# Three 16-tile query buffers, ten more gathers ahead of the slot reuse, and gathers paced by their slots alone

## What was changed

`QA` becomes three buffers of 16 tiles in place of two of 32. It no longer reaches over the attention weights' place, so eight further gathers (`NAGAIN`) go there when the `LATE` tiles have been turned; X lends 16 tiles instead of 14, which takes one more store. The slots of G are first reused ten tiles later. The gathers that are left for the loop wait for their slot alone; the terms `evenly` and `n // 2 - LEAD` are gone. Since the result columns from tile 128 on cover the eight places, the first copies there wait until these tiles are turned, and the even groups of results alternate between two banks of PSUM so that the first of them can be copied later. VectorE's query parts of 16 tiles are no longer halved.

```diff
-NKEPT = 14
+NKEPT, NAGAIN = 16, 8
...
-QP = 32
+QP, NQP = 16, 3
...
-SECOND_AT = KH_W // 2 + QP * 128
+SECOND_AT = KH_W // 2 + 2 * QP * 128
...
+            if NFIRST <= n < NFIRST + NAGAIN:
+                return rows_of(LATE + n - NFIRST)
-            k = n - NSPARE if n < NFULL else (n - NFIRST) % NBUF
+            k = n - NSPARE if n < NFULL else (n - NFIRST - NAGAIN) % NBUF
             return G[:, k * D:(k + 1) * D]
...
         def last_in(n):
 
-            return n - NFIRST + NSPARE if n < NFIRST + NBUF else n - NBUF
+            if n < NFIRST + NAGAIN:
+                return LATE + n - NFIRST
+            return n - NFIRST - NAGAIN + NSPARE if n < NFIRST + NAGAIN + NBUF else n - NBUF
...
+            sp.wait_ge(x_fin, B)
+            sp.wait_ge(x_st, 16 * (B - 1))
+            sp.dma_start(kept_dram[:, 2 * B - 2:2 * B], X[:, 2 * B - 2:2 * B, :]).then_inc(x_st, 16)
...
-        PIECES = [(0, QP), (QP, QP // 2), (QP + QP // 2, QP // 2), (2 * QP, QP), (3 * QP, QP)]
+        PIECES = [(0, 2 * QP)] + [(n, QP) for n in range(2 * QP, P, QP)]
...
-            return bank(4 + 2 * (g % 2), HX * B, GRP)
+            return bank(6 if g % 2 else 4 + g // 2 % 2, HX * B, GRP)
...
-            elif k == 2:
-                wait(turned, FREE_SECOND)
             elif k < NPA:
-                wait(prod, products_done((piece_start(k) - QP) // 2 - 1))
+                wait(prod, products_done((piece_start(k) - (NQP - 1) * QP) // 2 - 1))
...
-            first = {1: FREE_FIRST, 2: FREE_SECOND, 3: FREE_SECOND + 8, 4: QP + LAG + 1, NPA: P // 2 - 8, NPA + 1: P // 2 - 4}
+            first = {k: (piece_start(k) - QP) // 2 for k in range(2, NPA)} | {1: FREE_FIRST, NPA: P // 2 - 8, NPA + 1: P // 2 - 4}
...
                     if n < NFIRST:
                         pool.wait_ge(x_st, 16 * ((n - NFULL) // 2 + 1))
-                        pool.wait_ge(turned, min(evenly, n // 2 - LEAD))
+                        pool.wait_ge(turned, NTURNED - 1)
                     else:
-                        pool.wait_ge(turned, max(last_in(n) // 2 + 1, min(evenly, n // 2 - LEAD)))
+                        pool.wait_ge(turned, last_in(n) // 2 + 1)
                     gather(pool, n)
...
-                        pe.wait_ge(kh_cp[g % 2], g // 2)
+                        pe.wait_ge(kh_cp[g % 2], g // 2 - (1 if g >= NMIX + 2 and g % 2 == 0 else 0))
...
                     g = (q - 4 - LAG) // 4
+                    if g == NMIX + 1:
+                        g -= 1
+                    elif g == NMIX:
+                        continue
...
                             if g == NMIX:
+                                act.wait_ge(turned, (NFIRST + NAGAIN) // 2)
...
-                    half = (n + 1) // 2
+                    half = (n + 1) // 2 if k == 0 or k >= NPA else n
...
+                            if g == NMIX + 1:
+                                dve.wait_ge(turned, (NFIRST + NAGAIN) // 2)
```

More of the change, by code:

```diff
@@ L918, in build @@
         KHx = U[:, 0:KH_W].rearrange("p (a x n) -> p a x n", a=2, n=PITCH)
-        QA = U[:, KH_W // 2:KH_W // 2 + 2 * QP * 128].rearrange("p (k n j t h b) -> p k n j t h b", k=2, n=QP, j=KC, t=2, h=XC)
+        QA = U[:, KH_W // 2:KH_W // 2 + NQP * QP * 128].rearrange("p (n j t h b) -> p n j t h b", n=NQP * QP, j=KC, t=2, h=XC)
         QB = [a.rearrange("p (n j h b) -> p n j h b", n=QL, j=KC, h=XC) for a in (E1[:, :], U[:, KH_W:KH_W + 1024])]
@@ L932, in build @@
         NGRP = (NBLK + GRP - 1) // GRP
-        PIECES = [(0, QP), (QP, QP // 2), (QP + QP // 2, QP // 2), (2 * QP, QP), (3 * QP, QP)]
+        PIECES = [(0, 2 * QP)] + [(n, QP) for n in range(2 * QP, P, QP)]
         NPA = len(PIECES)
         PIECES += [(n, min(QL, NBLK - n)) for n in range(P, NBLK, QL)]
-        FREE_FIRST, FREE_SECOND = LATE // 2, (LATE + NLATE) // 2
+        FREE_FIRST = LATE // 2
         Q_CHAIN, Q_TURN, Q_FOUR = NSPARE // 2 + 1, NSPARE // 2 + 6, NSPARE // 2 + 16
@@ L988, in query_sides @@
                 return [(QB[(k - NPA) % 2][:, 0:w, j], QT[:, j, :, n0 - 1:n0 + w - 1].rearrange("p b s -> p s b"))]
-            out = QA[:, n0 // QP % 2, n0 % QP:n0 % QP + w, j]
+            out = QA[:, n0 % (NQP * QP):n0 % (NQP * QP) + w, j]
             low = QT[:, j, :, n0 - 1:n0 + w - 1] if n0 else QT[:, j, :, 0:w - 1]
@@ L1089, in products @@
                                 o = mixed(g)[:, j, :, :, n % GRP:n % GRP + r].rearrange("p t x n -> p n t x")
-                                rhs = QA[:, n // QP % 2, n % QP, j].rearrange("p t h b -> p t (h b)").unsqueeze(1) \
+                                rhs = QA[:, n % (NQP * QP), j].rearrange("p t h b -> p t (h b)").unsqueeze(1) \
                                     .to_broadcast([P, r, 2, XC * B])
```

## The computation

```python
pos_emb = rpe[hops]                              # 256 x 256 pairs, rows of 256 numbers
pe = pos_emb.reshape(Sq, Sq, NH, DH)
k_hop = jnp.einsum('bhvc,vmhc->bhvm', qh, pe)    # 8 batches, 8 heads of 32
qk = jnp.einsum('bhsd,bhtd->bhst', qh, k_scaled)
C = (qk + k_hop) * D                             # D is lower triangular in (s, t)
normalizer = jnp.maximum(jnp.abs(jnp.sum(C, axis=-1, keepdims=True)), jnp.exp(-max_log_D))
```

## Where the time went without the edit

| | |
|---|---|
| median of 3 runs | 802.3 us (801.32 to 804.8) |
| profiled execution | 800.69 us, span 798.9 us |
| PE busy | 732.2 us (92%) |
| DVE busy | 412.3 us (52%) |
| ACT busy | 350.1 us (44%) |
| POOL busy | 431.0 us (54%) |
| gathers (L317) into G | x203, mean 986 ns, 2.8 us from issue to landing |
| transposes of the tiles (L1012) | first at 164.7 us, last at 352.3 us |
| products (L1092) | last at 355.4 us |

### Profiler output for the unedited kernel

The page is one execution under the profiler, slowest core; times in us unless marked ns, Lnnn a source line. Parts: engine busy times, 40 slices in busy tenths (PEclk is TensorE's granted clock), DMA queues, the critical chain, the costliest instruction groups (busy, mean ns, idle before and its releaser), DMA issues. The chain is left out here.

```text
span 798.9 us, 17115 instructions
## 1 busy us (share of the span) xinstructions
PE 732.2 (92%) x5866; PEld 656.4 (82%) x5867; DVE 412.3 (52%) x986; ACT 350.1 (44%) x883; POOL 431.0 (54%) x504
## 2 busy tenths in 40 slices
PE   7999999889999999758878879999999999999992
PEld 4677777779999999657778656999999999999992
DVE  2467777656755444215999977233333333333320
ACT  1344434346664344216777441443444344434430
POOL 6567777766777777744456211244444444444442
PEclk8999999999999999996999999999999999999997
DMA  8334444432333633328967992221222122212221
GB/s 287 100 114 125 141 133 128 132 106 80 97 102 105 198 101 101 104 86 219 228 201 188 306 367 92 74 39 33 39 33 39 33 38 34 39 33 37 36 34 13
DMA packets 75285, 87.78 MB, mean 110 GB/s; under 512 B 11936, under 2 KB 65504, under 8 KB 75104
## 3 DMA queue, kind: packets, MB, share of 16 engines
q0 software_dynamic: 19824, 43.93, 22.8%
q1 hardware_dynamic: 51728, 39.59, 17.3%
q10 hardware_dynamic: 3680, 3.54, 1.3%
HBM read 75.57 MB, written 11.47 MB: 109 GB/s over the span
## 5 line engine op out<-in xcount | busy, mean ns | idle before, releaser
L317 POOL DMA_INDIRECT G<-in_rpe,hopi x203 | 200.1, 986 | 69.2 <-issue 49.9
L1899 ACT ACTIVATE G<-ps,U 128x128 f32<-128x128 f32 x312 | 84.9, 383 | 161.5 <-PE ps L1847 161.5
L1847 PEld LDWEIGHTS ps<-G,QT 128*128 128x128 f32 x1248 | 145.2, 192 | 1.9
L1847 PE MATMUL ps<-G,QT 128*128 128x128 f32 x1248 | 145.5, 275 | 0.0
L1856 PE MATMUL ps<-G 128*128 x624 | 142.1, 381 | 1.2 <-DVE G L2043 1.2
L1856 PEld LDWEIGHTS ps<-G 128*128 128x128 f32 x624 | 115.4, 190 | 16.3 <-issue 1.6
L1092 PE MATMUL ps<-U,PET 128*128 128x128 f32 (+3 forms) x768 | 99.4, 273 | 0.0
L1092 PEld LDWEIGHTS ps<-U,PET 128*128 128x128 f32 x768 | 93.1, 192 | 0.1
L960 DVE COPY PET<-ps 128x512 f32<-128x512 f32 x64 | 44.2, 690 | 89.7 <-PE ps L1012 88.9
L1801 POOL DMA_INDIRECT out<-G,slots x39 | 67.1, 1721 | 22.7 <-issue 22.7
L1131 ACT ACTIVATE PET<-ps 128x512 f32<-128x512 f32 (+1 forms) x63 | 37.4, 594 | 91.9 <-PE ps L1012 88.4
(11 more groups left out here) (240 smaller groups left out, 1210.5 us busy)
## 6 DMA issues: line engine op xcount, KB each, us to landing
G<-run_max SPq DMA_DIRECT2D x16, 512.0 KB, 7.7
U<-in_w SPq DMA_DIRECT2D x16, 512.0 KB, 7.4
G<-in_w SPq DMA_DIRECT2D x8, 1024.0 KB, 10.4
G<-in_rpe,hopi POOLq DMA_INDIRECT x203, 2.8
U<-in_ctx SPq DMA_DIRECT2D x8, 256.0 KB, 3.0
hidden_rows<-QT ACTq DMA_DIRECT2D x8, 256.0 KB, 7.4
out<-X SPq DMA_DIRECT2D x1, 2048.0 KB, 9.9
tokens_kept<-X SPq DMA_DIRECT2D x7, 256.0 KB, 2.4
```

The lines of the kernel that those rows point to most:

```text
L317: pool.indirect_dma_start(out=dst, out_offset=None, in_=rpe_d, in_offset=bass.IndirectOffsetOnAxis(ap=hopi[:, n:n + 1], axis=0)) \
L1847: mm = pe.matmul(bank(1 + 2 * u + c // 4, 4, P)[:, c % 4], w1c[u][:, k, c], hT[u][:, k, :], start=(k == 0), stop=(k == KC - 1))
L1899: ins = nc.scalar.activation(gel[u][:, c, :], bank(1 + 2 * u + c // 4, 4, P)[:, c % 4], ACT.Gelu, bias=b1c[u][:, c:c + 1])
```

## On the chip

About level: a run takes 0.42% less time than it did.

The changed kernel took 799.01 us (median of 23 runs, 795.99 to 801.76) and the kernel before 801.82 us (23 runs, 800.40 to 805.35). The ratio is 0.9958 with a 95% interval of 0.9946 to 0.9970: faster by 0.42%, or 3.4 us (2.4 to 4.3), where 5.1 us had been forecast. The means, 798.97 and 802.38 us, are 3.4 us apart, the medians 2.8.

The account below looks back on a forecast made before the run. The prediction took GpSimd's stream of gathers to bound the loop, with TensorE's own work as the next limit. Pauses of 2.3 and 2.8 us summed to a saving of 5.1 us, giving 797.2 us, range 794.5 to 799.8 us.

Parts of the forecast that it names:

- The stream of gathers bounds the loop: GpSimd's gathers set the loop's end; bringing them forward brings it forward, by 10.3 us at most before TensorE's work limits.
- The two pauses vanish: In GpSimd's stream, the idle times of 2.61 us at 180.12 and 3.10 us at 198.06 go, saving 5.1 us.
- savings of 2.3 and 2.8 us that add up: In GpSimd's stream: 2.3 us from no longer awaiting the seventh turned pair, 2.8 us from G's first slot; sum 5.1 us.
- the stream issues a gather every 1.25 us: From 198 us to the last gather at 349.31 us, GpSimd spends 0.95 us busy and 0.30 us issuing per gather.
- ScalarE's additional copies and the later result copies do not stall TensorE: In the loop, sixteen more ScalarE copies and held result copies fit TensorE's slack; otherwise 804 us, with slower at chance 0.04.
- Everything behind the loop moves forward with it: The stages behind the loop were to start earlier by what the loop's end gained.

## Review

### Why the prediction was near the mark and its gain too large

The forecast was 797.2 us, in a range of 794.5 to 799.8; the measured 799.01 us lies in it, near its slow end. The likelier outcome, faster by over 0.5%, with a chance of 0.64, did not come; 0.42% lies within 0.5%, which had 0.32. Half a microsecond of the nearness is luck: the forecast started from 802.3 us, the median of three runs, and 23 runs of the same kernel gave 801.82.

The main cause of the measured 3.4 us: GpSimd's stream of gathers, which sets the end of the bias loop, lost two pauses of 2.31 and 2.80 us, one for the old pace of the gathers and one for the first slot of G (the idle times of 2.61 and 3.10 us less the usual 0.30), and its gathers were stretched 1.63 us more by VectorE's query products, which multiply queries by a mask. From its first gather into U to the last gather the stream went from 197.02 to 193.44 us.

- *The stream of gathers bounds the loop, and TensorE, which waited 10.3 us for gathers before, can follow it forward.* Right. TensorE still waited 4.9 us for gathers after the change. In six of the seven profiles of this case the last products began 5.7 to 5.8 us behind the last gather, whether that came at 338.16 or at 349.31 us; with the pace terms alone taken out of the kernel before they began 6.5 us behind it.
- *The two pauses vanish, 5.1 us.* Right in size. With VectorE's query products cut to one tile each in both kernels, so that hardly any gather is stretched, the two streams are 5.0 us apart.
- *The two are savings of 2.3 and 2.8 us that add up.* Their sum is right for both together, but the first is no saving by itself. With the pace terms alone taken out of the kernel before, the second pause grew from 3.10 to 5.51 us and the time was 801.7 us against 801.35: nothing gained. With the old pace kept and the other changes made, it was 800.73 us against 801.35, a ratio of 0.9993 whose interval of 0.9981 to 1.0006 includes no change.
- *Apart from the pauses the stream issues a gather every 1.25 us.* This is the step that failed: it was taken as a constant of both kernels. In the profile before, 21 gathers from 186 us on already took 1.07 to 1.72 us in place of 0.95, and from 198.06 us to the last one they came every 1.30 us on average, not every 1.25; the prediction passed over that. What the gathers took above 0.945 us each came, from 186 us on, to an excess of 6.53 us before and 8.16 us after, because the change no longer halves VectorE's query products of 16 tiles: it makes twelve of 1.05 us where there had been eight of 1.05 and eight of 0.59. A gather that such a product holds ends 0.76 to 0.79 us behind the product's end. With the halving put back into the changed kernel the excess was 5.74 us and the stream 190.94 us, 2.5 us shorter. All of the additional stretch arose in some 19 us, from about 186 us on (3.37 us against 1.29 before, and 0.47 with the halving back); in the 41 us behind them the halves held gathers for longer in all, 2.30 us against 1.82.
- *ScalarE's additional copies and the later result copies do not stall TensorE.* Right: in the loop the gathers are TensorE's largest wait, 4.9 us, and it waited 1.5 us for ScalarE's copies, as before, and 1.0 us for VectorE's, after 0.7.
- *Everything behind the loop moves forward with it.* Held in the timed runs, 3.4 us for 3.6 us of stream. The one profiled execution does not show it: its stages behind the loop took 2.9 us longer than in the profile before (148.3 us against 145.4). That is put down to scatter: they took 145.4 to 147.9 us in the kernel before and two variants of it, and 145.8 to 148.3 us in the changed kernel and three variants.

The Trainium skill's page "SBUF — State Buffer", section "Who interferes with whom", says that a VectorE instruction with two inputs in SBUF contends with a GpSimd instruction that reads SBUF, and one with at most one such input, outside its two-port modes, does not. The trace agrees: products of the queries and a mask, both in SBUF, held gathers whose row numbers lie in SBUF (1.31 and 1.21 us), while a predicated copy whose data came from PSUM did not (0.94 us). The same section says that a probe did not show such products stalling a DMA. For these indirect gathers the measurement decides otherwise: with the products cut to one tile the excess fell from 8.16 to 0.78 us.

### What to carry to other kernels

Where one engine's stream sets the end, read the duration column of every instruction in it as well as its idle column: a stretched instruction is a wait that the lists of waits here do not show. When two waits stand in series on one stream, removing the first alone can pay nothing, since the second takes it up; count them together. When GpSimd issues gathers on the critical path, look which of them VectorE's products of two SBUF operands hold. Halving these products here took 2.5 us off the stream, though VectorE worked longer, but all of it in the 19 us where the halves held no gather; in the 41 us behind, where they held eight, it saved nothing.

### What the runs showed of the hardware

From 186 us on, an indirect gather of 0.95 us on GpSimd was lengthened to as much as 1.98 us while VectorE worked on two SBUF operands, and it ended 0.76 to 0.79 us behind the product that held it. A gather that had run 0.17 us when the product began was held, one that had run 0.41 us was not. With these products cut to one tile, which leaves most of their work out, the kernel before was 0.66% faster (795.47 us against 801.35) and the changed one 1.3% faster than the kernel before (791.55 us).
